# The order of the convolution section's TensorE fills in a Mamba block: pairs of projection tiles, then pairs of short fills

**Profiler page.** The page is one execution under the profiler, slowest core; times in us unless marked ns, Lnnn a source line. Parts: engine busy times, 40 slices in busy tenths (PEclk is TensorE's granted clock), DMA queues, the critical chain, the costliest instruction groups (busy, mean ns, idle before and its releaser), DMA issues.

```text
span 8084.0 us, 103864 instructions
## 1 busy us (share of the span) xinstructions
PE 7342.7 (91%) x30928; PEld 4274.5 (53%) x30928; DVE 6919.9 (86%) x7808; ACT 4674.8 (58%) x7452; POOL 5927.9 (73%) x3361
## 2 busy tenths in 40 slices
PE   7899999899999999999999899998999999999998
PEld 4555555555555555555555555555555555555554
DVE  5888888888888888888888888888888888888887
ACT  4656555566566555555655555555555565555554
POOL 4777777778777677777777777777767777777776
PEclk9999999999999999999999999999999999999999
DMA  3333433334433344333443333433334433344333
GB/s 133 126 123 139 146 135 132 122 136 150 147 129 132 127 143 145 135 122 131 138 151 139 125 125 139 146 136 132 128 128 150 146 130 122 138 140 149 124 131 121
DMA packets 493310, 1089.47 MB, mean 135 GB/s; under 512 B 30017, under 2 KB 293185, under 8 KB 427138
## 3 DMA queue, kind: packets, MB, share of 16 engines
q1 hardware_dynamic: 492674, 1081.95, 38.2%
HBM read 1045.93 MB, written 35.91 MB: 134 GB/s over the span
## 4 chain that ended last, share of the span: by engine, by line
PE 59%; DVE 16%; issue 14%; ACT 7%; POOL 3%; ACTq 0%; DVEq 0%; DMA 0%; POOLq 0%; SPq 0%
PE y L595 14%; PE drive L577 14%; PE bank L555 11%; DVE hbuf L946 10%; PE bank L478 9%; PE bank L494 8%; DVE u_mem L904 3%; POOL hbuf L1069 2%; DVE drive_v L934 2%; ACT dec L677 1%; PE bank L521 1%; ACT xnt L723 1%; ACT u_mem L748 1%; ACT x_res L747 1%; POOL v L1077 1%
## 5 line engine op out<-in xcount | busy, mean ns | idle before, releaser
L1069 POOL TENSOR_TENSOR hbuf<-hbuf,c_bc 128x1024 f32<-128x1024 f32 x2048 | 4826.5, 2364 | 1991.0 <-DVE hbuf L946 1984.5
L946 DVE TENSOR_TENSOR_SCAN hbuf<-dec,drive 128x512 f32<-128x512 f32 x2048 | 2484.7, 1213 | 694.4 <-PE drive L577 442.1
L677 ACT ACTIVATE dec<-dt,a_neg 128x508 f32<-128x508 f32 x4096 | 2635.6, 712 | 580.1 <-DVE hbuf L946 576.0
L595 PEld LDWEIGHTS y<-ident,hbuf 128*128 128x128 f32 x16384 | 1962.9, 144 | 1094.0 <-issue 911.8
L946 DVE TENSOR_TENSOR_SCAN hbuf<-dec,drive_v 128x512 f32<-128x512 f32 x2048 | 2446.5, 1195 | 0.0
L595 PE MATMUL y<-ident,hbuf 128*128 128x128 f32 x16384 | 2183.9, 278 | 99.2 <-POOL hbuf L1069 99.2
L577 PE MATMUL drive<-bd,vt 128*128 128x512 f32 x4096 | 2169.1, 612 | 107.9 <-DVE hbuf L946 102.4
L934 DVE TENSOR_TENSOR drive_v<-v_ps,b_bc 128x512 f32<-128x512 f32 x2048 | 1425.1, 696 | 108.0 <-issue 24.3
L478 PE MATMUL bank<-xnt,w_conv 128*128 128x512 f32 x2048 | 1036.7, 618 | 317.3 <-DVE u_mem L904 179.7
L577 PEld LDWEIGHTS drive<-bd,vt 128*128 128x128 f32 x4096 | 765.8, 194 | 1025.0 <-issue 788.3
L494 PE MATMUL bank<-wzo,xnt 128*128 128x512 f32 x2048 | 1004.3, 603 | 42.7 <-DVE dt L917 42.5
(11 more groups left out here) (80 smaller groups left out, 4563.8 us busy)
## 6 DMA issues: line engine op xcount, KB each, us to landing
c_bc<-bc_dram SPq DMA_DIRECT2D x512, 1024.0 KB, 4.7
b_bc<-bc_dram SPq DMA_DIRECT2D x512, 512.0 KB, 3.9
wzo<-in_in_proj_wt SPq DMA_DIRECT2D x62, 1024.0 KB, 6.5
wzo<-in_out_proj_wt SPq DMA_DIRECT2D x62, 1024.0 KB, 6.7
xs<-in_x SPq DMA_DIRECT2D x64, 512.0 KB, 3.8
gate_bc<-gate_rows_dram SPq DMA_DIRECT2D x128, 256.0 KB, 5.4
x_res<-in_x SPq DMA_DIRECT2D x128, 256.0 KB, 4.7
out<-x_res SPq DMA_DIRECT2D x128, 256.0 KB, 3.2
```

What stands on the lines that cost most here:

```text
L595: mm = pe.matmul(y[:, kb, 2 * b + j], hbuf[:, i % HRING, b, n], ident[:], start=False, stop=end, is_transpose=True)
L677: nc.scalar.activation(dec[:, c % 2, :, n, 1:T], seq(dt[:, k % 4])[:, :, 1:T], ACT.Exp, scale=a_neg[:, k, 4 * nq + n:4 * nq + n + 1]).then ...
L946: dve.tensor_tensor_scan(flat(hbuf[:, i % HRING, half]), flat(dec[:, c % 2, 2 * half + j]), flat(drive_v[:] if half else drive[:, j]), 0.0 ...
L1069: nc.gpsimd.tensor_tensor(hbuf[:, i % HRING], hbuf[:, i % HRING], c_bc[:, s % 2, :, j:SEQS:2].rearrange("p n b t -> p b n t"), ALU.mult).t ...
```

**Starting point.**

| what | value |
|---|---|
| time, median of 3 runs | 8068.96 us (8067.84 to 8091.88) |
| the profiled execution | 8085.9 us, span 8084.0 us |
| granted TensorE clock, mean | 0.976 |
| busy: PE, DVE, POOL, ACT | 91%, 86%, 73%, 58% |
| chain that ended last: PE, DVE, ACT, POOL | 59%, 16%, 7%, 3% |
| L577 drive: 2048 units | 2169.1 us busy |
| L595 states: 2048 units | 2183.9 us busy |
| L478 conv tiles: 256 | 1036.7 us busy, 317.3 us idle before them |
| L917 DVE, end of a `dt` fill | 680 ns each |
| L904 DVE, one tap | 740 ns each |
| one group's units 29 to 51, window 4204 to 4283 us | PE 68.97, DVE 65.56, ACT 46.27, POOL 56.33 us busy of 79; clock 0.98 |

**Reference program.**

```python
ada = silu(c) @ ada_w.T + ada_b;  shift, scale, gate = split(ada, 3)
xn = layernorm(x) * (1 + scale) + shift
x_in, z = split(xn @ in_proj_w.T, 2)
u = silu(causal_depthwise_conv(x_in, 4 taps) + conv_b)
dt_r, B, C = split(u @ x_proj_w.T, [64, 80])
dt = softplus(dt_r @ dt_proj_w.T + dt_proj_b);  A = -exp(A_log)
for each token:  h = h * exp(dt * A) + (dt * u) * B;  y = sum_n(h * C)
out = x + gate * (((y + u * D_param) * silu(z)) @ out_proj_w.T)
```

**Change tried.** The same fifteen fills are laid over the same stretch of units in another order. Since a fill's bank is its place in the list modulo two, `conv` 0 to 6 alternate between the banks in pairs; before, all eight used one bank. All engines follow the new order.

```diff
-    REST = lay([("conv", 0), ("dt", 6), ("conv", 1), ("dt", 7), ("conv", 2), ("gt", 0), ("conv", 3), ("gt", 1),
-                ("conv", 4), ("gt", 2), ("conv", 5), ("vt", 3), ("conv", 6), ("gt", 3), ("conv", 7)], 29.8, 47)
+    REST = lay([("conv", 0), ("conv", 1), ("dt", 6), ("dt", 7), ("conv", 2), ("conv", 3), ("gt", 0), ("gt", 1),
+                ("conv", 4), ("conv", 5), ("gt", 2), ("vt", 3), ("conv", 6), ("conv", 7), ("gt", 3)], 29.8, 47)
     REST += lay([("zn", 0)], 47, 49)
```

**Outcome.** Run time went up by 2.5%.

| | before | after |
|---|---|---|
| time, median | 8071.45 us (4 runs) | 8279.08 us (8274.84 to 8290.8, 4 runs) |
| ratio to before | | 1.0254, 95% interval 1.0233 to 1.0275 |
| span of the profiled execution | 8084.0 us | 8273.0 us |
| granted TensorE clock, mean | 0.976 | 0.958 |
| L577 drive, busy | 2169.1 us | 2213.5 us |

A forecast was written before the change was run, and what follows sets the result against it. TensorE was taken to set the pace; new waits of 11.0 us per group against 10.1 gave +0.9 us x 31 = +28 us, 8097 us, raised for the clock to 8105 us, range 8010 to 8190 us.

The forecast's parts named there:

- TensorE sets the pace, and the conv tiles' six waits, 10.1 us per group, vanish: Convolution section: TensorE busy 69 of 79 us; all six same-bank waits of conv tiles, 314 us over 31 groups, go.
- New waits behind the short fills, 11.0 us per group, 0.9 more than before: Fills behind just-made fills: 2.0 + 4.0 + 3.9 + 1.1 = 11.0 us per group against 10.1, +28 us in all.
- those of `conv` 2 (1.4 us, predicted 2.0 with `dt` 7's): `dt` 7 and `conv` 2 wait about 2.0 us per group, for ACT's drain of `conv` 1 and for `dt` 6's bank.
- `gt` 1 (0.4, not 0.6): The short fill `gt` 1 waits 0.6 us per group for `conv` 3.
- `conv` 4 (2.9, not 3.4): `conv` 4 waits 3.4 us per group for ACT's copy of `gt` 0, behind four operations on `conv` 3, decays and a scaling.
- `conv` 6 (0.6, not 1.6): `conv` 6 waits another 1.6 us per group for `gt` 2, behind a pair of decays.
- `vt` 3 waits 2.3 us for `conv` 5.: `vt` 3 waits 2.3 us per group for `conv` 5, much as `conv` 4 did before (2.17 us).
- `zn` 0 waits 1.1 us for the taps on `conv` 7.: After `conv` 7, `zn` 0 meets DVE's taps: 2.77 us less 1.7 us of drive and states leaves 1.1 us.
- The clock: it fell once in this section behind a wait, so "a little higher", 8 us.: Waits fewer and longer, one clock fall seen in this section: likeliest time put at 8105 us instead of 8097.
- The other side: ACT makes decays ahead of the drains, 7980 us.: `conv` 4 and `conv` 6 hardly wait behind decays: 4 us less per group, 7980 us; chance of faster 0.25.

The follow-up runs named there:

- this swap alone: Kernel before with one swap, `conv` 7 placed ahead of `gt` 3: 8200.53 us, ratio 1.015.

**Why the prediction was wrong.**

The main cause of the outcome: at its end the new order makes three waits of TensorE of 2.9, 4.9 and 2.6 us per group, where the longest before were 2.2, 2.8 and 2.2 us, and more often than before the clock falls to half behind them. Of the 189 us between the two profiled executions 122.5 us are the same 30928 matmuls taking longer, and 66.5 us are more waiting, as the banks are held longer. With TensorE kept busy through the three waits by repeated transposes (280 us more matmuls, and no bank free any sooner) the changed kernel took 8120.3 us and not 8279.1. These 159 us are more than the clock's part of the loss: some 39 us of them the kernel before pays as well, as it too has falls. The last part of the new order alone, from `conv` 4 on, took 8279.2 us, the whole loss.

- *TensorE sets the pace, and the conv tiles' six waits, 10.1 us per group, vanish.* Right: those waits, 314 us in all, are gone from the trace.
- *New waits behind the short fills, 11.0 us per group, 0.9 more than before.* The kind was right, the size was not: 397.4 us over 31 groups are 12.8, 2.7 more than before. Nor were the waits fewer: six per group before, six after. Smaller than said were those of `conv` 2 (1.4 us, predicted 2.0 with `dt` 7's), `gt` 1 (0.4, not 0.6), `conv` 4 (2.9, not 3.4) and `conv` 6 (0.6, not 1.6). Two were mis-sized the other way:
  - *`vt` 3 waits 2.3 us for `conv` 5.* It waited 4.9 us. The estimate let ACT drain `conv` 5 at once when it was complete. But ACT had a block of table loads and SiLUs of 6.3 us and four decays ahead of it, counted from `conv` 4's end. In the kernel before that block hid under TensorE's own waits. From `conv` 4's last product to `conv` 6's first there passed 13.1 us before (4251.6 to 4264.75) and 14.0 after (4100.1 to 4114.14): ACT's chain sets this stretch, and the 2.8 us wait that was taken away lay within it. With the block moved three units later `vt` 3 waited 2.2 us, and the changed kernel took 8195.3 us, though by 61 us less busy time and only 19 us less waiting.
  - *`zn` 0 waits 1.1 us for the taps on `conv` 7.* It waited 2.6 us. DVE was behind, with the 2.3 us of taps on `conv` 6 two units earlier and a copy of 0.4 us, and began the unit's scans some 1.7 us later than the drive allowed (4131.07, where the drive of that unit started at 4128.20 and a scan that waits for its drive starts 1.1 to 1.2 us after it elsewhere). With this swap alone in the kernel before, the time was 8200.5 us against 8077.8.
- *The clock: it fell once in this section behind a wait, so "a little higher", 8 us.* This is the step that failed most. TensorE's busy time rose by 122.5 us, and the profile before held the price: behind the 2.17 us wait of `conv` 4 the rows started 1.7 us apart for a whole pass of drive and states. I read one fall and did not ask behind which of the new waits there would be one, nor how often the old ones had one: before, the drive was slow (its two instructions took over 1.5 us, not 1.02) behind `conv` 4's wait in 19 of 30 groups, and behind those of `conv` 5 and `conv` 6 in 9 each. After, it was slow behind the 4.9 us wait in 30 groups of 30, behind the 2.9 us wait in 23, behind the 2.6 us wait in 26, and behind those of 1.4 us of `conv` 2 in none.
- *The other side: ACT makes decays ahead of the drains, 7980 us.* It didn't: ACT took its work in the order of the program, and `conv` 4 and `vt` 3 waited behind decays.

That the clock is a cause and not a companion is shown twice more. With `conv` 5 alone moved ahead of `gt` 2 the bank waits grew by 16.5 us, less than the 25 us given back at drives and states, and yet the kernel took 97 us more, with 97.8 us more busy time. And the kernel before, with 67 us of repeated transposes in one wait, took 8058.5 us and not 8079.1. The Trainium skill describes the pattern in "TensorE: Matmul & The Clock Gate", section "HAM oscillation — how this bites in real kernels": a kernel whose TensorE waits in every round starts each round on the slow clock and pays for the transition each time. The trace of the changed kernel agrees: over the 4 us behind the 4.9 us wait the mean granted clock was 0.50 to 0.55 in every group.

Open: which waits of 1.4 to 3 us have a fall of the clock behind them, and which not. In one program waits of the same length differed from group to group, and a change at one place moved falls at others. With `conv` 5 alone moved ahead of `gt` 2 there were 102 slow drives in place of 65, 25 of the 37 more behind waits that this swap did not touch: the drive behind the wait of `zn` 1, a z tile after the convolution section, was slow in 30 groups of 30 and not in 12.

**What to carry to other kernels.**

Where TensorE waits for a bank, follow the engine that drains it through its whole queue, from the last point at which both were level; a wait that is taken away inside such a chain only moves to its end. Price a wait at its length plus the slow matmuls behind it: here the 1 us waits of conv tiles cost only themselves, and one of 4.9 us had a fall behind it in every group, at some 2.6 us of busy time for each slow drive. This price is an average over the kernel, as falls of the clock also came and went behind waits that no edit touched. To learn what the clock costs, fill the wait with repeated matmuls that bring nothing sooner and compare the times; what comes back includes falls that the kernel before had too.

**What the runs showed of the hardware that was not expected.**

- Repeated work can save time: 280 us more matmuls made the changed kernel 159 us faster, 67 us more made the kernel before 21 us faster (0.9977, interval 0.9967 to 0.9986).
- The clock fell behind waits of only 2.17 us: behind `conv` 4's in 27 of 30 groups, in the kernel before with `conv` 5 alone moved ahead of `gt` 2. Behind waits of about 1 us of conv tiles for DVE it fell in none of 90 in the kernel before. Length alone does not decide: behind the wait of 1.37 us of the z tile `zn` 1, with one of 0.60 us right after it, the drive was slow in 30 of 30 groups with that one swap, and in 12 in the kernel before.
- A prevented fall can reappear behind another wait: with the 2.17 us wait of `conv` 4 filled in the kernel before, slow drives fell from 65 to 57 only, since those behind the wait of `conv` 5 rose from 9 to 17 and those behind `zn` 1 from 12 to 18.
